# Values of both head pairs in one block of column-tiled matmuls, in a fused attention and expert layer

### Which function is being tuned?

```python
# B, S, D = 4, 256, 256; 32 query heads, 8 key/value heads, head size 64
h = _rms(x, ln_w)
q = (h @ wq).reshape(B, S, NHEADS, HEAD_DIM)
k = (h @ wk).reshape(B, S, KVHEADS, HEAD_DIM)
v = (h @ wv).reshape(B, S, KVHEADS, HEAD_DIM)
q, k = _rope(q, k)
g = NHEADS // KVHEADS
k = jnp.repeat(k, g, axis=2)
v = jnp.repeat(v, g, axis=2)
scores = jnp.einsum('bqhd,bkhd->bhqk', q, k) / np.float32(np.sqrt(HEAD_DIM))
scores = jnp.where(causal[None, None], scores, jnp.float32(-1e+30))
attn = jax.nn.softmax(scores, -1)
o = jnp.einsum('bhqk,bkhd->bqhd', attn, v).reshape(B, S, NHEADS * HEAD_DIM)
x = x + o @ wo
# then: _rms, router with the top 4 of 16 experts, w1, w3, silu, w2
```

### Which lines change?

The products of the probabilities and the values of both pairs are made in one block of eight matmuls, each pair into its own half of the bank. The block stands where the block of pair 1 stood. ScalarE and DVE each copy the whole bank with one instruction for each step in place of two, and the semaphores count steps in place of pairs.

```diff
--- before.py
+++ after.py
@@ -381,23 +381,25 @@
                                           prob[:, p, h, blk * P:(blk + 1) * P], ident)
                 mm.then_inc(pT_ps, 1)
 
-            def value(g, b, p):
-
-                m = 2 * (4 * g + b) + p
-                pe.wait_ge(pT_set, m + 1)
-                wait(pe, ol_set, m)
-
-                for kt in range(2):
-                    pt = slice(2 * kt * P, 2 * kt * P + S - kt * P)
-                    for h in range(2):
-                        r = slice(h * HD, (h + 1) * HD)
-                        mm = pe.matmul(psum[r, PV, kt * P:S], v_sb[:, b, kt, :], pT[:, p, h, pt],
-                                       start=kt == 0, stop=kt == 1)
+            def value(g, b):
+
+                i = 4 * g + b
+                pe.wait_ge(pT_set, 2 * i + 2)
+                wait(pe, ol_set, i)
+
+
+                for p in range(2):
+                    for kt in range(2):
+                        pt = slice(2 * kt * P, 2 * kt * P + S - kt * P)
+                        for h in range(2):
+                            r = slice(h * HD, (h + 1) * HD)
+                            mm = pe.matmul(psum[r, PV, p * S + kt * P:(p + 1) * S], v_sb[:, b, kt, :], pT[:, p, h, pt],
+                                           start=kt == 0, stop=kt == 1)
                 mm.then_inc(pv_ps, 1)
 
             def output(g, b):
                 i = 4 * g + b
-                pe.wait_ge(ol_set, 2 * i + 2)
+                pe.wait_ge(ol_set, i + 1)
                 pe.wait_ge(attwo_split, g + 1)
                 wait(pe, x1_set, i)
                 for t in range(2):
@@ -428,23 +430,21 @@
                     proj(*nxt, 1)
                 if has1:
                     probT(*prv, 1)
-                    value(*prv, 0)
                 scores(g, b, 1)
                 if more:
                     qkT(*nxt)
                 if has2:
                     output(*before(*prv))
                 if has1:
-                    value(*prv, 1)
+                    value(*prv)
                 probT(g, b, 0)
 
             run_steps(pe, step)
             last = (KV - 1, B - 1)
             probT(*last, 1)
-            value(*last, 0)
             norm_T(4)
             output(*before(*last))
-            value(*last, 1)
+            value(*last)
             norm_T(5)
             output(*last)
 
@@ -622,15 +622,16 @@
             def probT_out(g, b, p):
                 m = 2 * (4 * g + b) + p
                 act.wait_ge(pT_ps, m + 1)
-                wait(act, pv_ps, m - 1)
+                wait(act, pv_ps, 4 * g + b)
                 act.activation(pT[:, p, :, :], psum[:, PT_BANK:PT_BANK + 2, 0:3 * P], ACT.Copy)\
                    .then_inc(pT_set, 1)
 
-            def value_hi(g, b, p):
+            def value_hi(g, b):
                 i = 4 * g + b
-                act.wait_ge(pv_ps, 2 * i + p + 1)
+                act.wait_ge(pv_ps, i + 1)
                 wait(act, wo_ps, i - 1)
-                act.activation(oT_hi[:, b % 2, p, :], psum[:, PV, 0:S], ACT.Copy).then_inc(oh_set, 1)
+                act.activation(oT_hi[:, b % 2, :, :], psum[:, PV, :].rearrange("p (a s) -> p a s", a=2), ACT.Copy)\
+                   .then_inc(oh_set, 1)
 
             def values(g, b):
                 i = 4 * g + b
@@ -659,24 +660,22 @@
                     values(*after(g, b))
                 if has1:
                     probT_out(*prv, 1)
-                    value_hi(*prv, 0)
                 if more:
                     q_out(*after(g, b))
                 if not more:
                     residual_squares(4)
                 exps(g, b, 1)
                 if has1:
-                    value_hi(*prv, 1)
+                    value_hi(*prv)
                 probT_out(g, b, 0)
 
             run_steps(act, step)
             root(4)
             probT_out(KV - 1, B - 1, 1)
-            value_hi(KV - 1, B - 1, 0)
             residual_squares(5)
             root(5)
             norm_hi(4)
-            value_hi(KV - 1, B - 1, 1)
+            value_hi(KV - 1, B - 1)
             residual_squares(6)
             root(6)
             norm_hi(5)
@@ -825,10 +824,10 @@
                 dve.wait_ge(exp_set, 2 * (4 * g + b) + p + 1)
                 dve.reciprocal(rinv[:, p, :, :], rsum[:, p, :, :]).then_inc(inv_set, 1)
 
-            def value_lo(g, b, p):
-                dve.wait_ge(oh_set, 2 * (4 * g + b) + p + 1)
-                dve.tensor_tensor(oT_lo[:, b % 2, p, :], psum[:, PV, 0:S],
-                                  oT_hi[:, b % 2, p, :].bitcast(F32), ALU.subtract).then_inc(ol_set, 1)
+            def value_lo(g, b):
+                dve.wait_ge(oh_set, 4 * g + b + 1)
+                dve.tensor_tensor(oT_lo[:, b % 2, :, :], psum[:, PV, :].rearrange("p (a s) -> p a s", a=2),
+                                  oT_hi[:, b % 2, :, :].bitcast(F32), ALU.subtract).then_inc(ol_set, 1)
 
             def residual(g, b):
                 dve.wait_ge(wo_ps, 4 * g + b + 1)
@@ -851,8 +850,6 @@
                     columns(*nxt, 0)
                     columns(*nxt, 1)
                 inverse(g, b, 0)
-                if has1:
-                    value_lo(*prv, 0)
                 maxima(g, b, 1)
                 if more:
                     k_out(*nxt)
@@ -860,15 +857,14 @@
                 if has2:
                     residual(*before(*prv))
                 if has1:
-                    value_lo(*prv, 1)
+                    value_lo(*prv)
 
             run_steps(dve, step)
             normed(4)
-            value_lo(KV - 1, B - 1, 0)
             normed(5)
             residual(KV - 1, B - 2)
             norm_lo(4)
-            value_lo(KV - 1, B - 1, 1)
+            value_lo(KV - 1, B - 1)
             norm_lo(5)
             normed(6)
             residual(KV - 1, B - 1)
```

### What did one profiled run look like?

One profiled execution on the slowest core, in us unless ns is written; L12 is line 12 of the kernel. 1 busy time (PEld: TensorE's weight loads), 2 busy tenths in 40 slices (PEclk: granted clock), 3 DMA queues, 4 the chain that ended last, 5 costly groups with the idle time before them and its releaser, 6 DMA issues.

```text
span 649.2 us, 12546 instructions
## 1 busy us (share of the span) xinstructions
PE 617.1 (95%) x4140; PEld 506.0 (78%) x4140; DVE 390.0 (60%) x834; ACT 314.3 (48%) x927; POOL 339.2 (52%) x397
## 2 busy tenths in 40 slices
PE   2979999999999999999997799999999999999997
PEld 2756877777788778777775678888888888888887
DVE  6565556565565555555564658666666666666665
ACT  4556666666666666666666462222222222222221
POOL 6148667776776777677687224333333333333330
PEclk9689999999999999999999799999999999999999
DMA  7100010100001010010003100111111111111001
GB/s 274 41 1 1 2 42 2 40 0 14 26 0 40 0 40 0 0 40 0 2 1 114 49 1 2 49 48 48 48 48 48 48 48 48 48 48 48 0 0 66
DMA packets 7545, 22.41 MB, mean 35 GB/s; under 512 B 738, under 2 KB 4324, under 8 KB 7524
## 3 DMA queue, kind: packets, MB, share of 16 engines
q1 hardware_dynamic: 7524, 22.14, 10.0%
HBM read 21.09 MB, written 1.05 MB: 34 GB/s over the span
## 4 chain that ended last, share of the span: by engine, by line
PE 89%; DVE 4%; POOL 3%; ACT 2%; issue 1%; DMA 0%; SPq 0%; DVEq 0%; ACTq 0%; POOLq 0%
PE psum L280 21%; PE psum L282 19%; PE psum L281 19%; PE psum L368 8%; PE psum L394 7%; PE psum L380 6%; PE psum L342 3%; PE psum L361 2%; ACT prob L618 1%; PE psum L345 1%; POOL rot L1016 1%; DVE xa L740 1%; PE psum L316 1%; PE psum L304 1%; POOL prob L1027 0%
## 5 line engine op out<-in xcount | busy, mean ns | idle before, releaser
L1027 POOL TENSOR_TENSOR prob<-prob,rinv 128x256 f32<-128x256 f32 (+1 forms) x128 | 103.2, 828 | 61.6 <-DVE rinv L826 61.6
L618 ACT ACTIVATE prob<-psum,nmax 128x128 f32<-128x128 f32 (+1 forms) x256 | 104.2, 423 | 45.0 <-DVE nmax L819 45.0
L961 POOL TENSOR_TENSOR exp_hi<-exp_raw,ones 128x1536 fp32r<-128x1536 f32 x16 | 44.0, 2749 | 155.3 <-PE psum L282 155.3
L280 PE MATMUL psum<-actT_hi,exp_hi 128*128 128x512 f32 x256 | 102.1, 399 | 0.7 <-DVE actT_lo L789 0.7
L282 PE MATMUL psum<-actT_hi,exp_lo 128*128 128x512 f32 x256 | 101.3, 396 | 0.0
L281 PE MATMUL psum<-actT_lo,exp_hi 128*128 128x512 f32 x256 | 100.9, 394 | 0.0
L914 DVE TENSOR_TENSOR aT_lo<-prod,aT_hi 128x512 fp32r<-128x512 f32 x64 | 70.8, 1106 | 47.5 <-ACT aT_hi L696 47.5
L696 ACT ACTIVATE aT_hi<-prod 128x512 fp32r<-128x512 f32 x64 | 40.5, 632 | 119.3 <-DVE prod L911 119.3
L1016 POOL TENSOR_TENSOR rot<-rc,rs_ 128x160 f32<-128x160 f32 x128 | 64.3, 525 | 46.2 <-DVE rs_ L808 45.1
L819 DVE TENSOR_REDUCE nmax<-psum 128x2 f32<-128x256 f32 (+1 forms) x128 | 65.4, 553 | 25.8 <-PE psum L368 25.5
L911 DVE TENSOR_TENSOR prod<-psum,sil 128x512 f32<-128x512 f32 x64 | 44.0, 688 | 50.9 <-ACT sil L693 30.5
(11 more groups left out here) (115 smaller groups left out, 1297.5 us busy)
## 6 DMA issues: line engine op xcount, KB each, us to landing
exp_raw<-in_expw SPq DMA_DIRECT2D x16, 768.0 KB, 4.3
att_raw<-in_attw SPq DMA_DIRECT2D x8, 640.0 KB, 3.9
xTs<-in_xT SPq DMA_DIRECT2D x4, 256.0 KB, 4.3
x_sb<-in_xn SPq DMA_DIRECT2D x1, 1024.0 KB, 5.5
res<-y SPq DMA_DIRECT2D x4, 256.0 KB, 2.2
rope_sb<-in_rope SPq DMA_DIRECT2D x1, 640.0 KB, 7.3
w_raw<-in_w2c SPq DMA_DIRECT2D x1, 256.0 KB, 3.4
w_sb<-in_w SPq DMA_DIRECT2D x1, 128.0 KB, 2.1
```

The source lines that it names most:

```text
L280: pe.matmul(out_ap, sh, mh, start=start, stop=False)
L618: ins = act.activation(prob[:, p, h, c], psum[:, S_BANK + h, c], ACT.Exp, bias=nmax[:, p, t, h:h + 1], accum_out=rsum[:, p, t, h:h + 1])
L1027: ins = pool.tensor_tensor(pr, pr, rinv[:, p, t, :, None].to_broadcast([P, 2, w]), ALU.mult)
```

### How fast was the old version?

| what | value |
|---|---|
| time, median of 3 runs | 648.14 us (645.27 to 648.35) |
| the profiled execution | 650.98 us, span 649.2 us |
| TensorE matmul busy | 617.1 us, 95% of the span |
| TensorE weight load busy | 506.0 us, 78% |
| DVE busy | 390.0 us, 60% |
| ScalarE busy | 314.3 us, 48% |
| GpSimd busy | 339.2 us, 52% |
| mean granted TensorE clock | 0.98 |
| share of TensorE in the chain that ended last | 89% |

### What did the forecast say?

TensorE was taken to bound the attention stage, only just, with the rotation level beside it. About 30 steps times 0.64 us, +19 us less a little, took 648 to 666 us, range 655 to 671.

### Faster or slower?

The kernel now needs 3.0% more time.

The changed kernel took 667.91 us (median of 6 runs, 665.98 to 670.83), and the kernel before, on the same chip, 648.25 us (645.27 to 650.15). The ratio is 1.0298, with a 95% interval of 1.0265 to 1.0331. The change costs about 19 us.

What follows compares the result with a forecast made beforehand.

Steps and rivals of the forecast that it cites:

- In front, nothing is won: Before the query and key transposes: rotation keeps its 2.6 us, so 0.8 us of work removed becomes 0.8 us of waiting.
- the rival: Rotation comes earlier as TensorE does; only the saved 0.17 us opening counts, 643 us; faster by over 0.5% given 0.07.
- Behind, the block grows by 0.64 us: Behind the output projection, where TensorE has no slack: doubling the values block adds about 0.64 us, with one opening paid.
- The number of steps: Attention stage: the 0.64 us was taken about 30 times, giving +19 us.
- The second scores can move forward: Their exponentials end at 201.32, so these scores can start some 0.7 us earlier and still end before the rotation.
- The joined copies don't matter: ScalarE and DVE save one instruction each per step but wait for TensorE; larger, later copies end before the next scores.
- A small reduction that did not come: At the query and key transposes: the freed queue lets them load at once, a little less than +19 us, unsized.
- level: At the query and key transposes, rotation and TensorE finish together; the first weight load waits 0.45 us a step.

### Why was the prediction right?

The kernel got slower by 19 us, as forecast (666 us forecast, 667.91 measured), and the cause is the one that was named.

**Main cause.** TensorE's work between the projection and the transposes of queries and keys covered a fixed delay: DVE's products and GpSimd's additions of the rotation, 2.6 us on GpSimd from its start. Before, the second scores ended just as the rotation did. The change took a block of 0.80 us out of this covered stretch and put it behind the output projection, where TensorE has no wait for it to fill. The transposes still begin when the rotation ends, so in each step TensorE idles about 0.70 us there, and then does the block anyway: the part of the step ahead of the transposes took 2.94 us where it had taken 2.96, and the part behind them 5.56 us where it had taken 4.90. With the block of pair 0 alone put back in front, and everything else as changed, the kernel took 649.74 us, and the idle time at the transposes fell from 22.1 to 2.5 us.

**In front, nothing is won: right.** The prediction had the rotation take its length whatever TensorE does. It took 2.60 us after and 2.62 before, and started 0.29 us behind the first weight load of the transposed probabilities in both. So the rival, by which the rotation would come earlier and the kernel win 5 us, falls. The step ran through the rotation's length: with the last two additions of each rotation left out, 0.55 us a step, the changed kernel went from 667.91 to 651.94 us, 16 us of the 17 that 31 times 0.55 makes. The same cut in the kernel before brought 4.1 us.

**Behind, the block grows by 0.64 us: right for the step.** The weight loads of the joined block are busy 1.28 us, against 0.63 for half of it, and a step took 10.53 us in place of 9.89. The Trainium skill, in TensorEngine Tiling (Array Packing), Key Properties, says that changing the tiling mode drains TensorE. The trace agrees in kind: in the kernel before, the weight loads idled 0.17 us for issue before the column-tiled block in front and 0.17 us behind it. With that block gone these two changes of mode are gone too. Here that saving fell into the stall: the second scores began earlier, but TensorE waited for the rotation all the same.

**The number of steps: partly luck.** The prediction multiplied by about 30 steps, and 30 times 0.64 us is the 19.2 us by which the traced span grew. But only 26 steps grew by 0.64 us. One grew by 0.28 us, and the first three and the last not at all, so the steps account for 16.8 us. Of the rest, 1.8 us came behind the last rotation, where the prediction had put nothing. There TensorE's longest wait for the exponentials grew from 1.2 to 2.2 us; why the whole came to 1.8 us was not tested.

**The second scores can move forward: right.** They needed the exponentials of their step. These released the first matmuls of the second scores after 0.24 us of idle weight loading, 0.7 us earlier against the rotation than before, and the scores ended 0.64 us ahead of the rotation's end.

**The joined copies don't matter: right.** They take 0.60 us on ScalarE and 0.69 on DVE and end before the next scores do (207.49 against 208.00 us). With the copies split again and the block left joined, the kernel took 670.09 us, no better than changed. With the copies joined and the block split, it took 649.74 us against 649.04 before. The Trainium skill, in Perfetto Trace Analysis, Optimizing Scalar/DVE Operations, says that grouping operations can improve throughput "if the engine is saturated". ScalarE was busy 48% of the span and DVE 60%, neither saturated, and in agreement with the page the two runs show nothing gained or lost by grouping.

**A small reduction that did not come.** A little was to be taken off the 19 us because the freed queue would let the transposes load at once. It hardly did: the first weight load needs the rotated data too and began 0.05 us after the rotation's end in both kernels, so the part in front won 0.02 us a step. These weight loads waited 34.6 us in all, where it was 13.8 us before.

**Where the reading was too coarse.** The prediction called rotation and TensorE "level" in the kernel before, and read 0.45 us a step as a wait of the weight loads for the rotation. With the rotation shortened, the same loads still idled 0.33 us, for issue alone, so in the step shown only 0.06 of its 0.39 us was the rotation's. The matmul row showed 200 us busy of 200 in mid-attention and only 1.8 us idle at the transposes, yet the step was 0.05 us shorter with the shorter rotation, 9.85 us in place of 9.90. The Trainium skill, in Perfetto Trace Analysis, Identifying the Most-Contended Engine, warns that matmul busy time is not a good measure of how close TensorE is to its limit. This trace agrees, with 0.05 us of waiting a step counted as busy. The whole kernel was 4.1 us faster by this cut, and these 0.05 us make a little over 1 us of it. The rotation was thus already slightly late before the change, and this made the covering block no less valuable.

**How not to read the chain after.** The chain that ended last gives GpSimd 28% in the changed kernel, against 3% before, and its costliest lines there are the normalisation and the rotation. GpSimd is not overloaded: in the 200 us in mid-attention it was busy 134.85 us, less than the 144.15 before, and in the step shown it sat idle 1.86 us for DVE's products before the rotation began. What counts is the delay from those products to the last addition, not GpSimd's amount of work.

### What carries over to other kernels?

In a software-pipelined loop, ask of each block not only what it costs but which other engine's delay it covers: look at what the instruction behind it waits for. If a block further on starts just as its input becomes ready, with TensorE seemingly full, then moving work out from in front of it turns that work into idle time of about the same length (here 0.80 us of work into 0.70 us of idling), and it is paid again where it lands. Joining two blocks saves about 0.15 us here (twice 0.80 us against 1.45). By these numbers it is worth doing only where both halves can stay beside the delay, or where something else takes the free place; neither was tried.

### What did the runs show of the hardware that was not expected?

A matmul row that shows no gap can hold a wait. Leaving out additions on GpSimd shortened the step in mid-attention from 9.90 to 9.85 us, with the same matmuls and no gap in the row in either kernel. The wait was visible only on the weight loads, as 0.39 us idle for the rotation in one step where issue alone takes 0.33.
